# Graph attention edge stage: one addition ahead of the weighing, aggregation right behind the table products

## The chip, the cores and the metric

The kernel runs on one NeuronCore of one Trainium2 chip. The metric is the device time of one execution in microseconds (us), taken as the median over several runs.

## The reference, cut to what matters

One graph attention layer, a normalised attention with a quadratic feature map, and a gated mix of eight experts are added to a residual stream of 6250 nodes with 256 channels (8 heads of 32). The change lies in the graph layer alone, which works on 206,250 edges sorted by destination:

```python
h = (x @ W.T).reshape(n, H, D)
alpha = einsum('ehd,hd->eh', h[src], a_src) + einsum('ehd,hd->eh', h[dst], a_dst)
enc = relu(edge_attr @ edge_W.T + edge_b).reshape(-1, H, D)
alpha = alpha + sum(enc * h[dst], axis=-1)
alpha = where(alpha >= 0, alpha, 0.2 * alpha)
ex = exp(alpha - segment_max(alpha, dst)[dst])
out = segment_sum(h[src] * ex[..., None], dst) / segment_sum(ex, dst)
```

## The kernel before, in words

The stages follow one another: the start, two node stages, the edge stage (`stage_edges`, from line 1471), the combination and the experts. The edge stage walks over the edges in D = 452 turns. A turn is 512 edges: two groups (`sub` 0 and 1) of two tiles of 128. Eight turns are a window (`KW` = 8), so there are 56.5 windows; the text calls the turns of a window turn 0 to turn 7, which is `k` in the code. One softmax bookkeeping (segment maxima, a carry from window to window) is made for a whole window, while the window behind it is being read: at turn `tau` the scores of the edges of `tau` are made, and the edges of `tau - 11` (`LAG` = 11) are weighed and those of `tau - 12` added up.

Every engine has its own list of instructions, written out by hand for each turn, and takes it strictly in order. Semaphores tie the lists together. These are the lists of a turn:

- **TensorE** (from line 1756): `spread_out(tau)`, the table products (L1718, L1722), which overwrite the one accumulator `ps_d` and so wait until VectorE has multiplied the turn before. Then `encode(tau + 2)` (L1707), `reduce(tau - 1)` (L1735), two small products in turn 1 (L1776) and turn 2 (L1780), and `aggregate(tau - 12)` (L1753), which needs VectorE's two additions of the turn before, because it overwrites `ps_a`, and the weighed rows. In turn 3 the exponentials of the window are turned behind that (L1787, L1790). In turn 0 `reduce` comes right behind `spread_out`, with `add_src` (L1742), which completes the window's scores.
- **VectorE** (from line 2011): `multiply(tau)` (two L1923), in every second turn `spreader` (L1917), `weigh(tau - 11)` (L2005), `add(tau - 12, 0)` and `add(tau - 12, 1)` (L1998). The two additions go to rows of `sums` whose numbers are read at run time and may be the same row, so the second waits for the semaphore of the first. Pieces of the window's bookkeeping stand between: in turn 0 `scores` (L1929) and two scans, in turn 1 `chain_runs` and `carry_on`, in turn 2 `pick` to `shift` (L1961 to L1975). In turn 3 the weighing comes last, because it needs the window's weights (`a_made`).
- **ScalarE** (from line 1873): in turn 0 `leaked` (L1815), for which `scores` waits; in turn 3 `exponents`; then `rectify(tau + 2)` (L1797), which overwrites an encoding buffer and so waits for `reduce(tau - 1)`; `take_src` (L1808, two of them in turn 7); in turn 3 `factors` (L1838) and `by_edge` (L1852), which signals `a_made`; in turn 7 `starts` (L1821, L1822); `put_exps(tau - 11)` (L1858), which writes the weights into the gathered rows; `one_hot` (four L1866 and one L1868).
- **GpSimd** gathers 128 rows at a time (L1695), four gathers in three turns of four. The function `released` ties each to an event of the other engines' turns, one of them a `reduce`. **SyncE** loads tables, edge features and the rows of the fourth turn, each behind a semaphore.

`take_src` in ScalarE's list is the first to need the gathered rows.

Of the kernel before, what the change touches and what calls it, by code (L numbers as in the profile page):

```python
# [37 lines left out]
KW = 8  # L38
# [5 lines left out]
def wait(eng, sem, value):  # L44


    if not (isinstance(value, int) and value <= 0):
        eng.wait_ge(sem, value)
# [1422 lines left out]
def stage_edges(nc, dims, ins, keep, scr):  # L1471


    D, NW, NJ, T = dims["D"], dims["NW"], dims["NJ"], dims["T"]
# [3 lines left out]
    LAG = KW + 3  # L1478
# [6 lines left out]
    with ExitStack() as st:  # L1485
# [107 lines left out]
        with nc.Block() as block:  # L1593
# [104 lines left out]
            @block.tensor  # L1698
            def _(pe):
                pe.wait_ge(set_up, 1)  # L1700
                pe.wait_ge(c_in, 16 * 6)

                def encode(d):
                    pe.wait_ge(feat_in[d // 2 % RP], 16 * (d // 2 // RP + 1))
                    wait(pe, enc_made, d)
                    for c in range(2):
                        last = PE.matmul(ps_f[:, c, :], w_rows[:, c * P:(c + 1) * P], feat[:, d // 2 % RP, d % 2, :], start=True, stop=True)  # L1707
                    last.then_inc(enc_done, 1)

                def spread_out(d):  # L1710
                    u, v, x = d % RL, d // 2 % 2, d % 2
                    pe.wait_ge(hot_made, d // 2 + 1)
                    pe.wait_ge(table_in[u], 32 * (d // RL + 1))
                    for c in range(2):
                        wait(pe, prod_made[c], d)
                    for sub in range(2):
                        for c in range(2):
                            PE.matmul(ps_d[:, c, sub * GE:(sub + 1) * GE], table[c * 64:(c + 1) * 64, u, sub, C:HALF],  # L1718
                                      hot[c * 64:(c + 1) * 64, v, x, sub * GE:(sub + 1) * GE], start=(sub == 0), stop=False, skip_group_check=True)
                    for c in range(2):  # L1720
                        for sub in range(2):
                            last = PE.matmul(ps_d[:, c, sub * GE:(sub + 1) * GE], table[:, u, sub, c * P:(c + 1) * P],  # L1722
                                             hot[:, v, x, sub * GE:(sub + 1) * GE], start=False, stop=True, skip_group_check=True)
                        last.then_inc(spread[c], 1)

                def reduce(d):
                    w, k = win(d)
                    if k == 0:
                        wait(pe, sc_made, w)
                    for c in range(2):  # L1730
                        pe.wait_ge(prod_made[c], d + 1)
                    for c in range(2):
                        for sub in range(2):
                            b = 2 * c + sub
                            last = PE.matmul(ps_s[32 * b:32 * (b + 1), :], head_sum[:, 28 - 4 * k:60 - 4 * k], enc[:, d % 3, c, sub * GE:(sub + 1) * GE],  # L1735
                                             start=(k == 0), stop=False, skip_group_check=True)
                    last.then_inc(reduced, 1)

                def add_src(w):
                    pe.wait_ge(awin_made, min(D, KW * (w + 1)))  # L1740
                    for t in range(TG):
                        last = PE.matmul(ps_s[:, t * P:(t + 1) * P], a_win[:, t, :], keep["ident"][:], start=False, stop=True, skip_group_check=True)  # L1742
                    last.then_inc(x_done, 1)

                def aggregate(d):
                    w, k = win(d)
                    pe.wait_ge(weighed, d + 1)
                    pe.wait_ge(exps_put, d + 1)
                    pe.wait_ge(hote_made, d + 1)
                    wait(pe, added, 2 * d)  # L1750
                    for sub in range(2):
                        for t in range(TG):
                            last = PE.matmul(ps_a[t * WN:(t + 1) * WN, sub, 0:SRC_W], hot_e[:, d % 3, 2 * sub + t, :], rows[:, d % R, 2 * sub + t, :],  # L1753
                                             start=True, stop=True, skip_group_check=True)
                        last.then_inc(summed[sub], 1)

                encode(0)
                encode(1)
                for tau in range(D + LAG + 1):
                    w, k = win(tau)  # L1760
                    if tau < D:
                        spread_out(tau)
                    if k == 0 and 0 < w <= NW:
                        if tau <= D:
                            reduce(tau - 1)
                        add_src(w - 1)
                    if tau + 2 < D:
                        encode(tau + 2)
                    if k > 0 and tau <= D:
                        reduce(tau - 1)  # L1770
                    if k == 1 and 0 < w <= NW:
                        pe.wait_ge(ends_made, w)
                        wait(pe, weighed, tau - LAG)
                        wait(pe, a_made, w - 1)
                        wait(pe, fac_made, w - 2)
                        PE.matmul(ps_end, head_of[:], ends[:].rearrange("p a k -> p (a k)"), start=True, stop=True).then_inc(ends_done, 1)  # L1776
                    if k == 2 and 0 < w <= NW:
                        pe.wait_ge(carry_made, w)
                        wait(pe, weighed, tau - LAG)
                        PE.matmul(ps_c, head_row[:], carry[:], start=True, stop=True).then_inc(carry_done, 1)  # L1780
                    if tau >= LAG + 1:
                        aggregate(tau - LAG - 1)
                    if k == 3 and 0 < w <= NW:
                        pe.wait_ge(prob_made, w)
                        wait(pe, weighed, KW * (w - 1))
                        for t in range(TG):
                            PE.matmul(ps_p.rearrange("p (k s t x) -> p t k s x", s=2, t=TG, x=H)[:, t], run_f[:, t * P:(t + 1) * P], perm[:],  # L1787
                                      start=True, stop=True, skip_group_check=True)
                        pe.wait_ge(gain8_made, w)
                        PE.matmul(ps_g, one[0:H, 0:1].to_broadcast([H, P]), gain8[:], start=True, stop=True).then_inc(turned_, 1)  # L1790

            @block.scalar
            def _(act):
# [79 lines left out]
                for tau in range(D + LAG + 1):  # L1873
                    w, k = win(tau)
                    if k == 0 and 0 < w <= NW:
                        leaked(w - 1)
                    if k == 2 and 0 < w <= NW:
                        keep_run(w - 1)
                        fall(w - 1)
                    if k == 3 and 0 < w <= NW:  # L1880
                        exponents(w - 1)
                    if tau + 2 < D:
                        rectify(tau + 2)
                    if k > 0 and tau - 1 < D:
                        take_src(tau - 1)
                    if k == KW - 1 and tau < D:
                        take_src(tau)
                    if k == 3 and 0 < w <= NW:
                        if w > 1:
                            factors(w - 1)  # L1890
                        by_edge(w - 1)
                    if k == KW - 1 and tau + 1 < D:
                        starts(w + 1)
                    if 0 <= tau - LAG < D:
                        put_exps(tau - LAG)
                    if 0 <= tau - LAG + 1 < D:
                        one_hot(tau - LAG + 1)

            @block.vector
            def _(dve):  # L1900
# [109 lines left out]
                for tau in range(D + LAG + 1):  # L2010
                    w, k = win(tau)
                    if tau < D:
                        multiply(tau)
                    if k == 0 and 0 < w <= NW:
                        scores(w - 1)
                    if tau % 2 == 1 and tau + 3 < D:
                        spreader((tau + 3) // 2)
                    if tau < LAG:
                        V.memset(sums[:, tau * NZ:min(NJ, (tau + 1) * NZ), :], 0.0).then_inc(cleared, 1)
                    if tau == LAG:  # L2020
                        dve.wait_ge(cleared, 3 + LAG)
                    chain = k if 0 < w <= NW else KW
                    if chain == 1:
                        chain_runs(w - 1)
                    elif chain == 2:
                        pick(w - 1)
                    if 0 <= tau - LAG < D and chain != 3:
                        weigh(tau - LAG)
                    if chain == 0:
                        forwards(w - 1)  # L2030
                    elif chain == 1:
                        carry_on(w - 1)
                    elif chain == 2:
                        pick_sum(w - 1)
                    if tau >= LAG + 1:
                        add(tau - LAG - 1, 0)
                    if chain == 0:
                        back(w - 1)
                    elif chain == 2:
# [457 lines left out]
```

## Time and profile before

| what | value |
|---|---|
| median of 3 runs | 3786.54 us (3784.53 to 3795.11) |
| profiled execution | 3797.55 us, of which the span is 3795.2 us |
| VectorE busy over the span | 2749.3 us, 72% |
| TensorE (matmuls) busy | 3344.3 us, 88% |
| ScalarE busy | 2173.5 us, 57% |
| GpSimd busy | 1767.5 us, 47% |
| edge stage | from about 771 us to about 2640 us |

The shares of the span mix stages with different limits; the edge stage has to be read by itself. A row of the timeline gives the start in us from the span's start, the duration in us, the engine, the line, the operation with the tile written and the tiles read, and how many instructions are merged in it; brackets give the idle time ahead of it and what ended it. Two instructions of one engine can overlap by some 0.07 us where nothing holds the second.

### The profile page before, as it was taken

Reading aid. Unit: us, or ns where it says so; the run is one execution under the profiler, and the core shown is the slowest. Engines: PE = TensorE matmul, PEld = TensorE weight load, DVE = VectorE, ACT = ScalarE, POOL = GpSimd, SP = SyncE. Lnnn points to the kernel's source line nnn. Section 1 sums busy time; section 2 is a strip of 40 time slices with the busy share of each in tenths; the row PEclk is TensorE's granted clock in tenths of the full one; section 3 lists DMA queues with packets and bytes.
Section 4 is the critical chain, followed back from the end, with each engine's and each line's share of the span. In section 5 each row is a group of like instructions: output and inputs, shape, how many; then the busy total and the mean of one; then the engine's idle time right before and its main releaser. Section 6 shows DMA issues by size and latency. Waiting matters only on the chain. (4 is left out here: it accounts for less than half of the span.)

```text
span 3795.2 us, 73701 instructions
## 1 busy us (share of the span) xinstructions
PE 3344.3 (88%) x21975; PEld 1727.3 (46%) x21975; DVE 2749.3 (72%) x5414; ACT 2173.5 (57%) x5896; POOL 1767.5 (47%) x1851
## 2 busy tenths in 40 slices
PE   7999899968888888888888888886999999999999
PEld 5444333323333333333333333333566666666665
DVE  7899566679999999999999999997623333333333
ACT  3666465547777777777777777775333333333333
POOL 2677667567777777777777777772000000000000
PEclk9999999989999999999999999997589999999999
DMA  6677788877887787778777877774210000000000
GB/s 209 185 218 217 231 294 296 260 218 231 231 233 233 229 231 231 230 230 232 228 230 231 232 230 230 230 230 120 66 39 10 0 10 10 0 10 10 0 10 10
DMA packets 387332, 623.97 MB, mean 164 GB/s; under 512 B 82504, under 2 KB 258087, under 8 KB 386736
## 3 DMA queue, kind: packets, MB, share of 16 engines
q1 hardware_dynamic: 289410, 355.73, 30.0%
q0 software_dynamic: 90464, 252.97, 23.7%
q10 hardware_dynamic: 7104, 11.01, 0.9%
q8 instruction: 166, 2.72, 0.3%
q14 instruction: 188, 1.54, 0.1%
HBM read 521.26 MB, written 98.17 MB: 163 GB/s over the span
## 5 line engine op out<-in xcount | busy, mean ns | idle before, releaser
L1695 POOL DMA_INDIRECT s_rows<-scratch_src_rows,s_idx_w x1356 | 1293.2, 954 | 551.9 <-issue 276.1
L2369 DVE SCALAR_TENSOR_TENSOR kx_y_all<-e_ps_o,kx_gate,kx_y_all 128x256 f32 (+1 forms) x392 | 173.5, 480 | 685.2 <-PE e_ps_o L2424 685.2
L1753 PE MATMUL s_ps_a<-s_rows,s_hot_e 128*64 128x264 f32 x3616 | 512.2, 402 | 172.3 <-DVE ke_sums L1998 140.9
L1923 DVE SCALAR_TENSOR_TENSOR s_enc<-s_enc,s_a_dst,s_ps_d 128x512 f32<-128x512 f32 x904 | 630.5, 738 | 4.2 <-PE s_ps_d L1722 4.0
L1797 ACT ACTIVATE s_enc<-s_ps_f 128x1024 f32<-128x1024 f32 x452 | 460.1, 1018 | 254.4 <-PE s_ps_s L1735 208.8
L2005 DVE TENSOR_TENSOR s_rows<-s_rows,s_ps_x 128x1024 f32<-128x1024 f32 x452 | 545.0, 1206 | 2.0 <-ACT s_a_w L1852 2.0
L1866 ACT ACTIVATE s_hot_e<-k_iota_row,s_rel_w 128x64 f32<-128x64 f32 x1808 | 480.6, 339 | 1.9 <-PE s_ps_a L1753 1.8
L2383 ACT ACTIVATE ke_sums<-e_ps,kx_b,kx_g 128x448 f32<-128x448 f32 x224 | 162.1, 724 | 513.9 <-PE e_ps L2403 513.9
L1998 DVE TENSOR_TENSOR ke_sums<-s_ps_a,ke_sums 128x264 f32 x904 | 383.3, 424 | 80.2 <-DVE ke_sums L1998 62.6
L1753 PEld LDWEIGHTS s_ps_a<-s_rows,s_hot_e 128*64 128x64 f32 x3616 | 252.4, 138 | 391.7 <-issue 281.6
L2403 PE MATMUL e_ps<-kx_xT,ke_sums 128*128 (+1 forms) x896 | 348.9, 543 | 6.2 <-PEq L180 6.2
L2424 PE MATMUL e_ps_o<-ke_sums 128*128 128x256 f32 x1568 | 347.6, 379 | 0.0
L2413 PE MATMUL e_ps<-ke_sums 128*128 128x448 f32 x896 | 345.9, 539 | 0.0
L2424 PEld LDWEIGHTS e_ps_o<-ke_sums 128*128 128x128 f32 x1568 | 297.8, 190 | 58.6 <-issue 20.8
L1735 PE MATMUL s_ps_s<-s_enc,s_head_sum 128*32 128x256 f32 x3616 | 291.1, 394 | 0.0
L1707 PE MATMUL s_ps_f<-s_feat,k_w_rows 128*128 128x512 bf16 x904 | 272.6, 384 | 16.5 <-DMA s_feat<-scratch_step_parts 15.3
L1722 PE MATMUL s_ps_d<-s_hot,s_table 128*128 128x256 bf16 x1808 | 278.6, 277 | 0.0
L1196 POOL DMA_INDIRECT kn_x_all<-scratch_src_rows,m_idx x228 | 226.6, 994 | 104.6 <-issue 49.8
L1266 ACT ACTIVATE m_feats<-m_ps_s 124x896 f32<-124x896 f32 x224 | 193.3, 915 | 140.7 <-PE m_ps_s L1208 140.7
L2389 ACT ACTIVATE ke_sums<-e_ps,kx_b,kx_g 128x448 f32<-128x448 f32 x224 | 162.2, 724 | 174.6 <-PE e_ps L2413 174.6
L1718 PE MATMUL s_ps_d<-s_hot,s_table 64*128 64x256 bf16 x1808 | 179.4, 272 | 88.0 <-DVE s_enc L1923 78.3
L1035 POOL DMA_INDIRECT n_rows<-scratch_src_rows,n_idx x224 | 212.6, 949 | 90.2 <-issue 51.2
(278 smaller groups left out, 4499.4 us busy)
## 6 DMA issues: line engine op xcount, KB each, us to landing
s_table<-scratch_dst_parts SPq DMA_DIRECT2D x904, 96.0 KB
s_rows<-scratch_pre_rows SPq DMA_DIRECT2D x113, 528.0 KB, 3.7
s_relb<-scratch_rel_rows SPq DMA_DIRECT2D x226, 256.0 KB
scratch_pre_rows<-kn_x_all SPq DMA_DIRECT2D x57, 528.0 KB
scratch_pre_rows<-n_rows SPq DMA_DIRECT2D x56, 528.0 KB
s_rows<-scratch_src_rows,s_idx_w POOLq DMA_INDIRECT x1356
s_feat<-scratch_step_parts SPq DMA_DIRECT2D x226, 54.0 KB
s_pen_w<-scratch_pen_rows SPq DMA_DIRECT2D x228, 48.1 KB
```

The lines of the kernel that those rows point to most:

```text
L1695: pool.indirect_dma_start(out=rows[:, d % R, m, :], out_offset=None, in_=scr["src_table"], in_offset=bass.IndirectOffsetOnAxis(ap=idx_w[:, ...
L1722: last = PE.matmul(ps_d[:, c, sub * GE:(sub + 1) * GE], table[:, u, sub, c * P:(c + 1) * P], hot[:, v, x, sub * GE:(sub + 1) * GE], start= ...
L1735: last = PE.matmul(ps_s[32 * b:32 * (b + 1), :], head_sum[:, 28 - 4 * k:60 - 4 * k], enc[:, d % 3, c, sub * GE:(sub + 1) * GE], start=(k = ...
L1753: last = PE.matmul(ps_a[t * WN:(t + 1) * WN, sub, 0:SRC_W], hot_e[:, d % 3, 2 * sub + t, :], rows[:, d % R, 2 * sub + t, :], start=True, s ...
L1797: A.activation(enc[:, d % 3], ps_f[:], ACT.Relu).then_inc(enc_made, 1)
L1866: A.activation(hot_e[:, d % 3, m, :], keep["iota_row"][:, 0:WN], ACT.Abs, bias=rel_w[:, w % 2, k * TD + m:k * TD + m + 1]).then_inc(dist_m ...
L1923: V.scalar_tensor_tensor(out=enc[:, d % 3, c, :], in0=enc[:, d % 3, c, :], scalar=a_dst[:, c:c + 1], in1=ps_d[:, c, :], op0=ALU.add, op1=A ...
L1998: V.tensor_tensor(y, ps_a[:, sub, 0:SRC_W], y, ALU.add).then_inc(added, 1)
L2005: V.tensor_tensor(v, v, by.unsqueeze(3).to_broadcast([P, TD, H, HD]), ALU.mult).then_inc(weighed, 1)
L2403: last = nc.tensor.matmul(ps[q][:, 0:W], w["W1"][:, e, c, m * P:(m + 1) * P], keep["xT"][:, c, bass.ds(i * 2 * W + hf * W, W)], start=(c = ...
L2413: last = nc.tensor.matmul(ps[q][:, 0:W], w["W2"][:, e, c, m * P:(m + 1) * P], h1[:, c, hf * W:(hf + 1) * W], start=(c == 0), stop=(c == 1))
L2424: last = nc.tensor.matmul(ps_o[q][:, r, :], h2[:, c, b * P:(b + 1) * P], w["Wo"][:, e, c, :], start=(c == 0), stop=(c == 1))
```

## The change

VectorE's list of a turn now has the first addition ahead of the weighing and the second behind it; in turn 3 the spreader stands between the additions and the weighing stays last. TensorE's `aggregate` comes right behind `spread_out` (and the small products of turns 1 and 2), with `encode` and `reduce` behind it. ScalarE's `put_exps` moves ahead of `rectify`, except in turn 3. No instruction is added or removed, and the functions called are the same.

```diff
 TensorE
                         add_src(w - 1)
-                    if tau + 2 < D:
-                        encode(tau + 2)
-                    if k > 0 and tau <= D:
-                        reduce(tau - 1)
                     if k == 1 and 0 < w <= NW:
...
                     if tau >= LAG + 1:
                         aggregate(tau - LAG - 1)
+                    if tau + 2 < D:
+                        encode(tau + 2)
+                    if k > 0 and tau <= D:
+                        reduce(tau - 1)
                     if k == 3 and 0 < w <= NW:
 ScalarE
                         exponents(w - 1)
+                    if k != 3 and 0 <= tau - LAG < D:
+                        put_exps(tau - LAG)
                     if tau + 2 < D:
                         rectify(tau + 2)
...
-                    if 0 <= tau - LAG < D:
+                    if k == 3 and 0 <= tau - LAG < D:
                         put_exps(tau - LAG)
 VectorE
-                    if tau % 2 == 1 and tau + 3 < D:
+                    chain = k if 0 < w <= NW else KW
+                    if tau % 2 == 1 and tau + 3 < D and chain != 3:
                         spreader((tau + 3) // 2)
...
-                    if 0 <= tau - LAG < D and chain != 3:
-                        weigh(tau - LAG)
+                    if tau >= LAG + 1:
+                        add(tau - LAG - 1, 0)
                     if chain == 0:
                         forwards(w - 1)
                     elif chain == 1:
                         carry_on(w - 1)
                     elif chain == 2:
                         pick_sum(w - 1)
-                    if tau >= LAG + 1:
-                        add(tau - LAG - 1, 0)
+                    elif chain == 3 and tau % 2 == 1 and tau + 3 < D:
+                        spreader((tau + 3) // 2)
+                    if 0 <= tau - LAG < D and chain != 3:
+                        weigh(tau - LAG)
                     if chain == 0:
                         back(w - 1)
...
                     if tau >= LAG + 1:
                         add(tau - LAG - 1, 1)
```

## Rows read from the trace of the kernel before

**Rows 1.** Table by stretch: us, busy time of each engine (instructions), clock, DMA

```profile
1600.00:1800.00 200.00, 163.63 (x1375) 76.87 (x1374) 191.71 (x345) 150.67 (x461) 141.20 (x149) 1.00 0.80 231
```

**Rows 2.** Waits of VectorE, 830 to 2595 us: total us, times, longest

```profile
DVE ke_sums L1998 <- DVE ke_sums L1998: 61.7, 289, 0.6
DVE ke_sums L1998 <- issue: 8.6, 39, 0.6
```

**Rows 3.** Timeline of VectorE: end of a turn 2, then its turn 3

```profile
1822.07 0.42 DVE L1998 TENSOR_TENSOR ke_sums<-s_ps_a,ke_sums 128x264 f32 x1
...
1823.27 1.40 DVE L1923 SCALAR_TENSOR_TENSOR s_enc<-s_enc,s_a_dst,s_ps_d 128x512 f32<-128x512 f32 x2
...
1824.98 0.42 DVE L1998 TENSOR_TENSOR ke_sums<-s_ps_a,ke_sums 128x264 f32 x1
1825.61 0.43 DVE L1998 TENSOR_TENSOR ke_sums<-s_ps_a,ke_sums 128x264 f32 x1 [0.21 <-DVE ke_sums L1998]
1825.96 1.21 DVE L2005 TENSOR_TENSOR s_rows<-s_rows,s_ps_x 128x1024 f32<-128x1024 f32 x1
```

**Rows 4.** Costliest groups: count, then busy us, mean ns, idle before

```profile
L1695 POOL DMA_INDIRECT s_rows<-scratch_src_rows,s_idx_w x1356 | 1293.2, 954 | 551.9 <-issue 276.1
```

**Rows 5.** Timeline of TensorE: its turn 3

```profile
1821.02 0.59 PE L1707 MATMUL s_ps_f<-s_feat,k_w_rows 128*128 128x512 bf16 x2
1821.54 0.64 PE L1735 MATMUL s_ps_s<-s_enc,s_head_sum 128*32 128x256 f32 x8
1822.64 1.11 PE L1753 MATMUL s_ps_a<-s_rows,s_hot_e 128*64 128x264 f32 x8 [0.46 <-DVE ke_sums L1998]
1823.85 0.71 PE L1787 MATMUL s_ps_x<-s_perm,s_run_f 128*128 128x128 f32 x4
1824.49 0.38 PE L1790 MATMUL s_ps_x<-s_gain,s_one 8*128 8x8 f32 x2
```

**Rows 6.** Timeline of ScalarE: the same turn 3, up to the window's weights

```profile
1824.80 0.23 ACT L1808 COPY s_a_win<-s_rows 128x32 f32<-128x32 f32 x1
1824.94 0.35 ACT L1838 ACTIVATE s_fac<-s_ps_x,s_first 128x8 f32<-128x8 f32 x1
1825.19 0.34 ACT L1852 COPY s_a_w<-s_ps_x 128x256 f32<-128x256 f32 x1
```

**Rows 7.** Timeline of VectorE: last addition of turn 6, turn 7, turn 0

```profile
1837.89 0.43 DVE L1998 TENSOR_TENSOR ke_sums<-s_ps_a,ke_sums 128x264 f32 x1 [0.21 <-DVE ke_sums L1998]
1838.24 1.39 DVE L1923 SCALAR_TENSOR_TENSOR s_enc<-s_enc,s_a_dst,s_ps_d 128x512 f32<-128x512 f32 x2
...
1842.07 1.40 DVE L1923 SCALAR_TENSOR_TENSOR s_enc<-s_enc,s_a_dst,s_ps_d 128x512 f32<-128x512 f32 x2
1843.38 0.42 DVE L1929 TENSOR_TENSOR s_sc<-s_ps_s,s_run_f 128x256 f32<-128x256 f32 x1
```

**Rows 8.** Timeline of TensorE: its turn 7

```profile
1836.36 0.40 PE L1718 MATMUL s_ps_d<-s_hot,s_table 64*128 64x256 bf16 x4 [0.20 <-DVE s_enc L1923]
...
1837.66 0.64 PE L1735 MATMUL s_ps_s<-s_enc,s_head_sum 128*32 128x256 f32 x8
1838.47 1.11 PE L1753 MATMUL s_ps_a<-s_rows,s_hot_e 128*64 128x264 f32 x8 [0.18 <-DVE ke_sums L1998]
```

**Rows 9.** Timeline of ScalarE: its turn 7, then turn 0

```profile
1838.42 1.02 ACT L1797 ACTIVATE s_enc<-s_ps_f 128x1024 f32<-128x1024 f32 x1 [1.04 <-PE s_ps_s L1735]
1839.34 0.38 ACT L1808 COPY s_a_win<-s_rows 128x32 f32<-128x32 f32 x2
...
1839.91 0.24 ACT L1858 COPY s_rows<-s_a_w 128x32 f32<-128x32 f32 x1
1840.02 1.07 ACT L1866 ACTIVATE s_hot_e<-k_iota_row,s_rel_w 128x64 f32<-128x64 f32 x4
1841.12 0.51 ACT L1868 ACTIVATE s_hot_e<-s_hot_e,s_one 128x256 f32<-128x256 f32 x1
1841.97 0.38 ACT L1815 ACTIVATE s_run_f<-s_ps_s 128x256 f32<-128x256 f32 x1 [0.34 <-PE s_ps_s L1742]
```

More of the change, by code:

```diff
@@ L2021, in _ @@
                         dve.wait_ge(cleared, 3 + LAG)
-                    chain = k if 0 < w <= NW else KW
                     if chain == 1:
```

## The prediction

> **What bounds the kernel now.** I read the table by stretch first, in the middle of the edge stage: of 200 us VectorE is busy for 191.71, TensorE for 163.63, ScalarE for 150.67 and GpSimd for 141.20, with TensorE's granted clock at 1.00, its upper level of 2.4 GHz [rows 1]. Only VectorE has no room, so its list of instructions sets the length of a turn and the others wait for it. What it does lose the view of waits tells: the second addition of a turn waits for the first, 61.7 us in 289 cases, and 39 more of the same length (8.6 us) are put down to issue [rows 2]; together 328 waits of 0.21 us. The timeline shows one: the additions start 0.63 us apart (1824.98, 1825.61), while the instruction behind an addition that does not wait for it starts after 0.35 us (1825.61 to 1825.96) [rows 3]. So a pair costs 0.28 us too much: 0.21 as idle time and 0.07 as the overlap that two unheld instructions have. GpSimd's 1356 gathers are four in three turns of four, which makes 452 turns, 56.5 windows [rows 4]. In turns 0 and 2 something already stands between the additions, so six turns in eight pay: 6 x 56.5 = 339, of which the view has 328.
>
> **The change, part by part.** No instruction is added or taken away, so all is in order and waits.
>
> *VectorE.* Weighing (in turn 3 the spreader) between the additions covers the wait: 328 x 0.28 = 92 us less. The ends are 328 x 0.21 = 69, if the overlap does not come back, and 339 x 0.28 = 95. The cover needs the first half of the aggregation when the multiplications end, 1.31 us into a turn (1842.07 to 1843.38) [rows 7]. Aggregation starts 0.23 us into the turn (1838.47 against 1838.24) [rows 7, 8], and even the whole of its 1.11 us is over at 1.34: its first half is in time, and if both halves were needed 0.03 us would be lost. That is what the move on TensorE is worth.
>
> *TensorE.* Before, encode and reduce ran while VectorE was weighing, and only the aggregation stood behind the last addition. Now all three stand behind it, as program order has the aggregation first and the aggregation waits for that addition. What an encode costs is 0.52 us to the next instruction (1821.02 to 1821.54), 0.07 less than its own 0.59 [rows 5]. No row has an unheld instruction behind an aggregation; I take its 1.11 us less the same 0.07, so 1.04, between 1.11 (no overlap) and 0.97 (twice as much). Reduce takes 0.64 less 0.07, so 0.57. In the seven other turns this lateness meets slack; in two places I find that it does not.
>
> Turn 3 (times from the start of VectorE's turn 3, 1823.27). The last addition of turn 2 starts at -1.20 [rows 3] and the aggregation at -0.63, as before. Then encode at 0.41, reduce at 0.93, and the turning of the exponentials (L1787) at 1.50, where it was at 0.58 [rows 5]. Its second part starts 0.64 later, at 2.14, and ends at 2.52. ScalarE: rectify starts 0.76 after a reduce has (1837.66 to 1838.42) [rows 8, 9], at 1.69; take_src 0.92 later, as 1838.42 to 1839.34 [rows 9], at 2.61; factors 0.14 later at 2.75, by_edge 0.25 later at 3.00, ending at 3.34 [rows 6]. The weighing waits for by_edge. VectorE came to it at 2.69 (1825.96) and now comes 0.28 earlier, at 2.41. Stall: 0.93 us. Behind it only VectorE's next multiplication is queued, and TensorE's aggregation of turn 4 waits for the weighing too, so nothing hides it.
>
> Turns 7 and 0 (times from the start of turn 7, 1838.24). Aggregation at 0.23, encode at 1.27, reduce at 1.79, rectify at 2.55, where it was at 0.18 [rows 9]. From there ScalarE's own list has no gap: rectify to the last one_hot instruction took 2.70 (1838.42 to 1841.12), of which put_exps had 0.11 (1839.91 to 1840.02), now gone; so 5.14, and after 0.51 less 0.07 the list comes to leaked, at 5.58. Before, leaked started at 3.73 and waited 0.34 for TensorE [rows 9]; that product is no bound now (take_src ends at 3.85, and add_src with its 0.7 us follows). Leaked takes 0.38: 5.96. VectorE asks for it in scores, which was 5.14 into this stretch (1843.38) [rows 7] and is now 0.28 earlier, 4.86. Stall: 1.10 us.
>
> The plain turns. TensorE's round is 1.04 + 0.52 + 0.57 + 0.78 (table products: 1836.36 to 1837.66 less the encode's 0.52) [rows 8] = 2.91. A turn with a spreader was 3.83 (1838.24 to 1842.07) [rows 7] and becomes 3.55; without it 3.15, since the spreader takes 0.40 (1823.27 to 1824.98 less 1.31) [rows 3]. The table products start at 0.23 + 1.04 + 0.52 + 0.57 = 2.36, and their first half is there at about 3.0 to 3.2. Turn 6, the one without spreader or bookkeeping, may lose 0.1: 0 to 6 us in all; I take 0.
>
> *ScalarE's put_exps* goes into the wait ahead of rectify (1.04 us in [rows 9]; put_exps is 0.24 long); it brings the 0.11 counted above. *Queues:* GpSimd's gathers that wait for a reduce are let go some 2.4 us later within the turn, but take_src, which needs their rows, stands behind a rectify that waits for a reduce itself and moves as far; GpSimd is 141 of 200 us busy. SyncE's load of features waits for an encode three turns ahead of the use. Without this cover ScalarE would wait for rows; that is a rival below.
>
> **Sum.** 57 windows x (0.93 + 1.10) = 116 us more, 92 less: +24 us. The profiled execution took 3797.55 us (its span 3795.2), so 3822; the median of the runs is 11 us lower, 3786.54, and that gives 3811. Ends: an overlap of 0.14 takes 8 off and 95 instead of 92 saves 3 more, so +13; no overlap adds 8, a signal's travel to VectorE of 0.07 at each stall (as from TensorE's 1824.87 to ScalarE's 1824.94 [rows 5, 6]) adds 8, turn 6 adds 6 and a saving of 69 adds 23, of which I take about half together: +47. The likeliest case's own range is 3798 to 3842.
>
> The Trainium skill, "VectorE: DVE Perf Modes", section "The DRAIN you can't avoid", speaks against the saving: a flush follows every VectorE operation, and a semaphore between two operations costs nothing extra. By that the sum would be +116. The trace does not agree: 0.63 us from an addition to the addition that waits for it, 0.35 to an instruction that does not [rows 3].
>
> **The rivals.**
> 1. *One of the two stalls is not there* (faster). Turn 0 decides: leaked was ready 1.03 us before scores needed it (3.73 + 0.38 against 5.14) [rows 7, 9], so if ScalarE comes to leaked less than 0.75 us later than before, VectorE never sees it. It would need a rectify that reduce does not hold; against it speaks the bracket, which names reduce for 1.04 us. Without turn 0's stall 3786.5 - 92 + 53 = 3748, without turn 3's 3757.
> 2. *Neither is there* (faster): 3786.5 - 92 = 3695. VectorE's lists alone speak for it; both walks above against it.
> 3. *Both are smaller*, 0.2 to 0.3 us each, since starts of waiting instructions are known to 0.05 us and the walks have some eight steps: within 11 us of before.
> 4. *The gathers are late* (slower): they are let go 2.4 us later and ScalarE's take_src waits for rows after all. If half of that reaches VectorE once a window, 57 x 1.2 = 68 more: 3879. For it: GpSimd's list is long, 141 of 200 us [rows 1]; against it: take_src moves as far as the releases.
> 5. *The pair keeps its 0.63 us* (slower): what the wait covers is a flush that any following instruction pays, so nothing is saved: 3786.5 + 116 = 3903. Against it, the 0.35 us above.
> 6. *TensorE's clock falls* (slower). TensorE has to idle through the stall of turn 0, on top of the pause in which its turn 1 waits for the end of VectorE's turn 0 (L1776). At 1.2 GHz a round of 2.91 us would be 5.8, against a turn of 3.15, so one such turn a window costs 2.7 x 57 = 151 us: 3937. The granted clock of 1.00 through all windows of the stretch, with their shorter pauses, speaks against it [rows 1]. The Trainium skill, "TensorE: Matmul & The Clock Gate", section "HAM oscillation - how this bites in real kernels", tells of kernels whose clock falls in the pauses between bursts of products.
>
> **How the numbers follow.** The forecast (two stalls outweigh the saving) has 0.56, rival 1 0.11, rival 2 0.07, rival 3 0.18, rivals 4, 5 and 6 0.04, 0.02 and 0.02. The range of 3745 to 3845 holds the forecast, rival 3 and rival 1 and leaves 0.15 out. About 0.3% (11 us) is what a measurement of this kernel can tell from no change. Faster: 0.11 + 0.07 = 0.18. Same: 0.18. Slower: 0.56 + 0.04 + 0.02 + 0.02 = 0.64.
>
> **What would show it.** In the profile after, VectorE's waits for its own addition (L1998) should be gone; new ones should stand at the weighing (L2005), for by_edge (L1852), about 0.9 us in some 56 cases, and at scores (L1929), for leaked (L1815), about 1.1 us in as many; ScalarE's wait before rectify should end about 2.5 us into a plain turn. VectorE's busy time should not change. I am wrong on the first step if additions still stand 0.63 us apart or wait for TensorE, on the others if L2005 or L1929 do not wait.

## The result: 3.6% slower, in the direction forecast and nearly six times as far

The changed kernel takes 3927.0 us (median; 3919.1 to 3946.4) against 3789.4 us for the kernel before on the same chips: a ratio of 1.036, 95% interval 1.034 to 1.038, or 137 us more. Forecast were 24 us more (3811 against 3786.5), in a range up to 3845, so the time lies far outside. The profiled execution of the changed kernel is the shortest of its eleven (3906.8 us, span 3904.4), and that of the kernel before is longer than its median, so the rows below hold 109 us of the 137. The shortest has the highest mean granted clock, 0.946, and the longest (3946.4 us) the lowest, 0.932.

The profile after, first the same table by stretch as [rows 1]: us, busy time of TensorE's products, TensorE's weight loads, VectorE, ScalarE and GpSimd (instructions), TensorE's granted clock, DMA share and GB/s.

```profile
1600.00:1800.00 200.00, 164.66 (x1281) 69.78 (x1282) 180.64 (x328) 141.41 (x434) 133.84 (x140) 0.94 0.75 217
```

VectorE has fallen from 191.71 us busy to 180.64 of 200: it waits now. And the granted clock reads 0.94 where it read 1.00. The second number is the one to stop at. Then the waits of VectorE after, 830 to 2695 us (line numbers of VectorE are 2 higher than before; total us, times, longest):

```profile
DVE s_sc L1931 <- ACT s_run_f L1815: 59.4, 52, 2.0
DVE s_rows L2007 <- ACT s_a_w L1852: 42.7, 51, 1.8
DVE s_enc L1925 <- PE s_ps_d L1722: 36.2, 44, 1.8
DVE s_enc L1925 <- ACT s_enc L1797: 17.7, 15, 1.9
DVE ke_sums L2000 <- issue: 8.9, 55, 0.5
```

The 61.7 us that an addition waited for an addition [rows 2] are gone. In their place stand the two waits of the forecast: scores for leaked, 59.4 us in 52 cases, 1.14 each (forecast 1.10), and the weighing of turn 3 for by_edge, 42.7 us in 51 cases, 0.84 each (forecast 0.93). The third and fourth row were not forecast: the multiplication waits for table products and for rectify, 54 us. Where these come from, TensorE's waits show; first the largest at this place before (830 to 2595 us), then the same wait after (830 to 2695):

```profile
PE s_ps_x L1776 <- DVE s_ends L1944: 75.9, 55, 1.5
```

```profile
PE s_ps_x L1772 <- DVE s_ends L1946: 145.4, 54, 3.0
```

It is the product on the ends in turn 1, which waits for the end of VectorE's turn 0: a pause of 1.38 us before, of 2.69 after. Now the same pause in two windows of the changed kernel, in the table by stretch, turn 0 and turn 1 of each, the window that starts at 1737.15 first, then the one that starts at 1805.26:

```profile
1737.15:1743.13 5.98, 3.39 (x29) 1.54 (x22) 4.90 (x11) 5.00 (x18) 4.46 (x6) 1.00 0.94 292
1743.13:1747.05 3.92, 3.42 (x30) 1.52 (x30) 3.92 (x9) 1.24 (x3) 1.76 (x3) 1.00 0.37 110
...
1805.26:1812.23 6.97, 3.43 (x30) 1.54 (x22) 4.97 (x10) 5.17 (x18) 5.33 (x6) 1.00 0.90 271
1812.23:1817.01 4.78, 4.62 (x28) 1.57 (x28) 3.88 (x10) 1.06 (x3) 1.83 (x2) 0.64 0.24 67
```

In the first window the clock stays at 1.00 and turn 1 takes 3.92 us. In the second it is 0.64 over turn 1, which means most of the turn at the lower of the two levels, 1.2 GHz, and turn 1 takes 4.78. TensorE's timeline shows what that does, first in the window without a fall, then in the one with it:

```profile
1743.26 0.22 PE L1772 MATMUL s_ps_x<-s_ends,s_head_of 128*8 128x32 f32 x2 [2.67 <-DVE s_ends L1946]
1743.47 1.11 PE L1753 MATMUL s_ps_a<-s_rows,s_hot_e 128*64 128x264 f32 x8
1744.52 0.60 PE L1707 MATMUL s_ps_f<-s_feat,k_w_rows 128*128 128x512 bf16 x2
1745.05 0.64 PE L1735 MATMUL s_ps_s<-s_enc,s_head_sum 128*32 128x256 f32 x8
1745.62 0.39 PE L1718 MATMUL s_ps_d<-s_hot,s_table 64*128 64x256 bf16 x4
...
1812.36 0.23 PE L1772 MATMUL s_ps_x<-s_ends,s_head_of 128*8 128x32 f32 x2 [2.74 <-DVE s_ends L1946]
1812.61 1.23 PE L1753 MATMUL s_ps_a<-s_rows,s_hot_e 128*64 128x264 f32 x8
1813.77 1.04 PE L1707 MATMUL s_ps_f<-s_feat,k_w_rows 128*128 128x512 bf16 x2
1814.74 1.08 PE L1735 MATMUL s_ps_s<-s_enc,s_head_sum 128*32 128x256 f32 x8
1815.75 0.61 PE L1718 MATMUL s_ps_d<-s_hot,s_table 64*128 64x256 bf16 x4
```

Both pauses are 2.7 us long. Behind the second one encode and reduce take 1.04 and 1.08 us instead of 0.60 and 0.64, and the table products of turn 2 start 3.39 us behind the product on the ends instead of 2.36. VectorE's turn 2 waits for them, and for a rectify that stands behind the late reduce.

Cut at VectorE's first multiplication of each turn, windows 2 to 54 of the two profiled executions have these mean lengths in us:

```
turn            0     1     2     3     4     5     6     7    window
before        4.73  4.10  4.56  3.82  3.91  3.92  3.44  3.83   32.32
after         6.23  4.65  4.61  4.72  3.78  3.56  3.20  3.56   34.32
after - before +1.50 +0.55 +0.05 +0.90 -0.13 -0.36 -0.24 -0.27  +2.00
```

The turns 5 to 7 have their 0.28 us back, or nearly, turns 0 and 3 pay the two stalls, and turn 1, where the forecast has 0.28 less, is 0.55 longer. 40 of these 53 windows hold a stretch at the lower clock; they take 34.74 us on the mean, the 13 others 33.04. Most of the lower clock lies in turn 1, some in turn 4 (11 windows). The kernel before has no such stretch in any of the 53.

### The profile page after: what moved, and what is told of

Its sections match the earlier page's. It is cut to its first block and busy times, and to the rows that moved or that the text cites. A ratio compares the mean times of both kernels' runs of the same rounds, so it can differ in the third digit from the quotient of the medians.

```text
span 3904.4 us, 73700 instructions
## 1 busy us (share of the span) xinstructions
PE 3445.5 (88%) x21975; PEld 1690.6 (43%) x21975; DVE 2750.1 (70%) x5414; ACT 2173.4 (56%) x5896; POOL 1778.2 (46%) x1851
## 5 line engine op out<-in xcount | busy, mean ns | idle before, releaser
L1753 PE MATMUL s_ps_a<-s_rows,s_hot_e 128*64 128x264 f32 x3616 | 557.2, 431 | 140.4 <-DVE ke_sums L2000 84.9
L1925 DVE SCALAR_TENSOR_TENSOR s_enc<-s_enc,s_a_dst,s_ps_d 128x512 f32<-128x512 f32 x904 | 630.9, 738 | 60.2 <-PE s_ps_d L1722 40.5
L1707 PE MATMUL s_ps_f<-s_feat,k_w_rows 128*128 128x512 bf16 x904 | 298.8, 415 | 17.8 <-DMA s_feat<-scratch_step_parts 16.2
L1735 PE MATMUL s_ps_s<-s_enc,s_head_sum 128*32 128x256 f32 x3616 | 305.3, 411 | 0.0
L1722 PE MATMUL s_ps_d<-s_hot,s_table 128*128 128x256 bf16 x1808 | 288.0, 284 | 0.0
L2417 PEld LDWEIGHTS e_ps<-ke_sums 128*128 128x128 f32 x896 | 170.2, 190 | 166.5 <-issue 166.5
```

What stands on the lines that cost most here:

```text
L1925: V.scalar_tensor_tensor(out=enc[:, d % 3, c, :], in0=enc[:, d % 3, c, :], scalar=a_dst[:, c:c + 1], in1=ps_d[:, c, :], op0=ALU.add, op1=A ...
L2417: last = nc.tensor.matmul(ps[q][:, 0:W], w["W2"][:, e, c, m * P:(m + 1) * P], h1[:, c, hf * W:(hf + 1) * W], start=(c == 0), stop=(c == 1))
```

## The experiments

Two theories for the loss beyond the two stalls stood at first. Theory A: the longer pause lets TensorE's clock fall, and the slow products behind it make the turns longer. Theory B: the clock falls in time that is idle anyway, and something else is late. Ratios below are against the kernel before, measured along with each run.

**VectorE's part alone** (e1_vec), **and with ScalarE's** (e9_vec_act). The edit is the VectorE hunks of the change, with the order of before on TensorE; the second has ScalarE's hunks too.

> VectorE's part of the change alone; TensorE and ScalarE keep the order of before. Both theories: the pair of additions no longer waits, and the two stalls at the weighing of turn 3 and at scores do not come, since encode and reduce are back in the time in which VectorE weighs. 328 x 0.28 = 92 us less: about 3697 us, granted clock 1.00 in the edge stage; up to 3730 if GpSimd's list of gathers becomes the bound. If instead the first addition now waits for the aggregation (the reason for which the change moved it), some 0.2 us a turn comes back and the time is 3780 or more.

> VectorE's and ScalarE's part of the change, TensorE in the order of before. ScalarE's part frees 0.11 us of its list behind rectify, where VectorE does not wait: 3702 us as e1_vec, within 8. If the weights put early let the aggregation start sooner, 5 to 15 us less.

Measured: 3701.6 us, ratio 0.976 (0.974 to 0.978), and 3696.0 us, 0.975 (0.973 to 0.977). The two intervals overlap, so ScalarE's part by itself is worth nothing that can be told. The table by stretch of e1_vec, and all that VectorE's waits list from 830 to 2500 us:

```profile
1600.00:1800.00 200.00, 172.94 (x1448) 80.52 (x1448) 198.11 (x366) 157.83 (x485) 150.31 (x157) 0.99 0.83 241
```

```profile
DVE ke_sums L1998 <- PE s_ps_a L1753: 2.1, 4, 0.5
DVE ke_sums L1998 <- issue: 1.6, 10, 0.2
DVE s_sc L1929 <- ACT s_run_f L1815: 1.4, 4, 0.5
```

VectorE is busy for 198.11 of 200 us. The saving is 3793.2 - 3701.6 = 91.6 us, the term of the sum to within 1 us. And the first addition waits for the aggregation four times in this stretch, each time in a window in which the clock fell (four of 53): the move on TensorE, made so that the aggregation is there in time, was not needed. GpSimd's list did not become the bound.

**TensorE's part alone** (e2_pe): the TensorE hunks, VectorE and ScalarE as before.

> TensorE's part of the change alone; VectorE and ScalarE keep the order of before. Nothing is saved at the additions. The stalls at the weighing of turn 3 and at scores are each 0.28 us smaller than in the changed kernel, as VectorE comes that much later: 0.65 and 0.9 us. Stalls alone: 3793 + 57 x 1.55 = 3881 us. With the clock that falls in the longer pause (some 70 to 100 us by e5_pause and by the changed kernel's windows): 3950 to 3985 us.

Measured: 3922.3 us, ratio 1.034 (1.032 to 1.036), lower than expected: the two stalls are there (60.2 us in 51 cases, 37.9 in 47, from 830 to 2600 us), but the clock fell in 13 of 53 windows only. So this part alone costs 128 us, and the whole change costs about the same although it saves 92 at the additions: there the clock falls in 40 windows. The aggregation also waits for `put_exps` here (69.0 us, 103 times), which the whole change puts earlier in ScalarE's list and for which its TensorE never waits; so this run is not just the whole change without the saving.

**The pause alone** (e5_pause): the kernel before, with encode and reduce moved in turn 1 only.

```diff
-                    if tau + 2 < D:
+                    if k != 1 and tau + 2 < D:
                         encode(tau + 2)
-                    if k > 0 and tau <= D:
+                    if k > 1 and tau <= D:
                         reduce(tau - 1)
...
                         aggregate(tau - LAG - 1)
+                    if k == 1:
+                        if tau + 2 < D:
+                            encode(tau + 2)
+                        if tau <= D:
+                            reduce(tau - 1)
```

> The kernel before, but in turn 1 alone TensorE has encode and reduce behind the product on the ends and the aggregation. This makes the pause 1.1 us longer and adds no stall in turns 3 and 0. Theory A: the granted clock falls below 1.00 in the edge stage and the time rises by 30 to 90 us. Theory B: VectorE's list still sets the time, 3785 to 3797 us.

Measured: 3896.9 us, ratio 1.027 (1.025 to 1.029). One turn in eight, no stall in turns 0 and 3, and 104 us. The table by stretch and TensorE's waits, 830 to 2695 us:

```profile
1600.00:1800.00 200.00, 166.61 (x1286) 71.67 (x1286) 179.13 (x323) 138.80 (x425) 133.20 (x137) 0.91 0.73 212
```

```profile
PE s_ps_x L1776 <- DVE s_ends L1949: 129.3, 54, 2.7
PE s_ps_d L1718 <- DMA s_table<-scratch_dst_parts: 54.8, 54, 2.6
PE s_ps_f L1707 <- DMA s_feat<-scratch_step_parts: 38.8, 46, 1.7
```

The pause is 2.39 us and the clock 0.91, as theory A has it. But TensorE also waits for tables and features, which it never did before, so theory A is not alone.

**The same with the pause filled** (e8_pausefill). Six products whose results are overwritten unread stand in the pause:

```diff
                     if k == 1 and 0 < w <= NW:
+                        pe.wait_ge(sc_made, w)
+                        for _ in range(6):
+                            PE.matmul(ps_s[:, 0:P], keep["ident"][:], keep["ident"][:], start=True, stop=True, skip_group_check=True)
                         pe.wait_ge(ends_made, w)
```

> The kernel with the longer pause in turn 1 alone (e5_pause, 3897 us, granted clock 0.91 in a window of 200 us) with the six idle products of e3_fill in that pause. Theory A (the clock that falls is the whole loss of 104 us there): clock back at 1.00 and 3793 to 3810 us. Theory B (the later encode and reduce of turn 1 are late for something, and the clock is a by-product): 3880 to 3900 us.

Measured: 3828.2 us, ratio 1.009 (1.007 to 1.011). 69 of the 104 us are back, and in 53 windows no turn 1 holds a stretch at the lower clock any more. 34 us stay. The waits for loads stay as well, and so do falls of the clock in turn 4 (29 windows; 22 in e5_pause). TensorE from 830 to 2600 us, then SyncE:

```profile
PE s_ps_d L1718 <- DMA s_table<-scratch_dst_parts: 55.3, 53, 2.4
PE s_ps_f L1707 <- DMA s_feat<-scratch_step_parts: 35.7, 45, 1.8
```

```profile
SPq L1609 <- ACT s_hot_e L1868: 258.2, 55, 5.0
```

```profile
SPq L1609 <- ACT s_hot_e L1876: 450.2, 53, 8.6
```

The middle row is SyncE's of the kernel before (830 to 2595 us), the last that of e8_pausefill (830 to 2600). L1609 is the load of a window's distances (`load_dist`), which SyncE has in its list in turn 3 and which waits for the one_hot of turn 1 on ScalarE. That one_hot stands behind rectify, and so behind the reduce that was moved. Theory C: this load holds the tables behind it back.

**With that load moved as well** (e11_pausefill_dist), from turn 3 to turn 6 of SyncE's list:

```diff
-                    if k == 3:
+                    if k == 6 or (d == D - 1 and k < 6):
                         load_dist(w)
```

> e8_pausefill (3828 us) with SyncE's load of the distances of a window moved from turn 3 to turn 6 of its list; it is used a window later. In e8_pausefill SyncE waits there for ScalarE's one_hot of turn 1, which reduce has made late, and TensorE waits 55.3 us in 53 cases for tables, with the clock falling in turn 4. Theory C (that load holds back the tables behind it, and the 34 us left over before are this): 3794 to 3803 us, granted clock 1.00. Theory B (encode and reduce of turn 1 are late for something else): 3820 to 3830.

Measured: 3793.1 us against 3789.4, ratio 1.0004 (0.9992 to 1.0015). No window of 53 has a fall of the clock, and TensorE waits for no load. So the 104 us of e5_pause are two things, and no third that these runs can tell (the interval ends at 6 us): 69 us the clock behind the pause, 35 us tables that a blocked SyncE brings late, with the falls that they cause. The split is by this order; the load was not moved without filling the pause.

**The changed kernel with the pause filled** (e3_fill), and **with a shorter pause** (e4_turn1: in turn 1 encode and reduce ahead of the product on the ends, as before).

> The changed kernel with six more products of 128x128 f32 on TensorE in turn 1, in the pause in which it waits for the end of VectorE's turn 0; their results are overwritten unread. Theory A (the pause lets the clock fall to 1.2 GHz and the slow products behind it make the turns longer): granted clock near 1.00, every window about 32.8 us as in the changed kernel's windows without a fall, time 3789 + 57 x 0.55 = 3820 us, up to 3835. Theory B (the clock falls in idle time and costs nothing; stalls and late loads are the whole loss): 3927 us as the changed kernel, within 15 us, or more.

> The changed kernel, but in turn 1 alone TensorE has encode and reduce ahead of the product that waits for the end of turn 0, as before. The pause becomes 1.1 us shorter. Theory A: the clock falls more seldom or not at all, 3820 to 3880 us. Theory B: turn 1 has no stall of its own, so 3915 to 3930 us.

Measured: 3851.3 us, 1.015 (1.013 to 1.017), and 3859.7 us, 1.018 (1.016 to 1.020). Both theories' numbers for e3_fill missed; it lies nearer to A. Filling gives back 0.021 of the ratio, 81 us, and the shorter pause nearly as much (0.019), though in e4_turn1 17 of 53 windows still hold a fall. In e3_fill the clock is 0.99 between 1000 and 2400 us, and no turn 1 of the 53 windows holds a fall. What is left is in VectorE's waits, 830 to 2640 us:

```profile
DVE s_sc L1934 <- ACT s_run_f L1818: 64.6, 53, 3.0
DVE s_rows L2010 <- ACT s_a_w L1855: 50.8, 54, 1.0
DVE ke_sums L2003 <- issue: 8.6, 53, 0.5
```

The second stall reads 0.94 us on the mean, as the walk has it (0.93). The first reads 1.22, near the walk's 1.10, but by luck: in 28 of 53 windows it is 0.91 to 1.02 us, less than the walk, and in the 25 others 1.10 to 3.0. In each of these 25 TensorE's `add_src` waits for `take_src`, and in 18 of them `take_src` waits for gathered rows; the two rows, 830 to 2640 us:

```profile
PE s_ps_s L1742 <- ACT s_a_win L1811: 16.0, 26, 2.1
```

```profile
ACT s_a_win L1811 <- DMA s_rows<-scratch_src_rows,s_idx_w: 10.6, 18, 2.0
```

What the first stall has above 0.94 us is 15 us in all. Together the stalls are 115 us; less 92 saved, that is 23 of the 58 us that e3_fill is slower than before. The third row of the waits is new: the addition behind scores, with 0.16 us in 53 cases, 9 us. Each of these three waits also loses the overlap of 0.07 us that the prediction counted at the additions; by that, an estimate, 160 x 0.07 = 11 us more. Seven windows still have a fall, nearly all of it in turn 4, and are 1.43 us longer than the rest: 10 us. About 5 us stay without a name.

**One stall taken away at a time** (e6_turn3, e7_turn7: e3_fill with encode and reduce ahead of the aggregation in turn 3, or in turn 7).

```diff
+                    if k == 3:
+                        if tau + 2 < D:
+                            encode(tau + 2)
+                        if tau <= D:
+                            reduce(tau - 1)
                     if tau >= LAG + 1:
                         aggregate(tau - LAG - 1)
```

> The changed kernel with the idle products (e3_fill, 3851 us), and in turn 3 alone encode and reduce ahead of the aggregation as before. Walk of turn 3: the turning of the exponentials starts at about 0.8 us instead of 1.50, by_edge is over at about 2.4 to 2.6, and the wait of the weighing, 50.8 us in 54 cases, goes but for 0.1 to 0.2 each: 42 to 48 us less, 3803 to 3809. If the wait comes from elsewhere, 3840 to 3851.

> The changed kernel with the idle products (e3_fill, 3851 us), and in turn 7 alone encode and reduce ahead of the aggregation as before. Walk of turn 7: rectify starts at about 1.2 us into the turn instead of 2.55, so scores finds leaked ready and the wait of 64.6 us in 53 cases goes; the first addition of turn 7 may wait 0.2 us for the aggregation. 57 x 1.0 = 57 us less, 3794 us. If the wait at scores has another cause (late gathered rows in take_src), it stays and the time is 3840 to 3851.

Measured: 3827.3 us, 1.010 (1.008 to 1.012), and 3841.7 us, 1.013 (1.011 to 1.015). Each edit acts on the wait that it names, and each gives back less than expected. With turn 3 restored the weighing waits 27.4 us instead of 50.8, 0.54 each: the expected 0.1 to 0.2 left too little. With turn 7 restored scores waits 16.3 us instead of 64.6, but the first addition of turn 7 now waits for the aggregation, which comes that much later; VectorE's waits in e7_turn7, 830 to 2600 us:

```profile
DVE s_rows L2015 <- ACT s_a_w L1860: 46.4, 51, 1.0
DVE ke_sums L2008 <- PE s_ps_a L1753: 34.0, 54, 0.7
DVE s_sc L1939 <- ACT s_run_f L1823: 16.3, 28, 1.2
```

The 48 us gone at scores are 34 us at the addition. Half an order is no cure.

**SyncE's load in the changed kernel** (e10_dist), and with the pause filled (e12_fill_dist).

> The changed kernel (3927 us) with the same move in SyncE's list. Theory C: turns 3 and 4, on the mean 4.72 and 3.78 us, come to their medians of 4.57 and 3.60, so 57 x 0.33 = 19 us less, 3908 us; the fall of the clock in turn 1 stays. If SyncE's list is no part of the loss: 3922 to 3932.

> The changed kernel with the idle products (e3_fill, 3851 us) and the same move in SyncE's list, so that of the loss the two stalls of the walk and late gathers are left. The walk: 3793 + 57 x (0.94 + 1.22 - 1.68) = 3820 us with the waits as e3_fill has them; turn 0 is on the mean 0.2 us longer than its median, by late gathers, which adds 12: 3832. By theory C e3_fill loses 57 x (0.12 + 0.03) = 9 us in turns 4 and 5, so 3842 if nothing else goes.

Measured: 3918.3 us, 1.034 (1.032 to 1.037), and 3862.7 us, 1.018 (1.015 to 1.022). Neither interval is clear of the kernel without the move (1.036 and 1.015), so in the changed kernel, whose window is longer anyway, the late load costs nothing that these runs can tell. Theory C holds for the kernel before with a longer pause; for this one it is not shown. In e12_fill_dist the clock fell in turn 4 in 12 windows of 53 instead of 7; why these vary is open.

## Why the prediction was wrong, by its own steps

- *The saving at the additions, 92 us*: right, 91.6 us in e1_vec.
- *The cover by TensorE's move, worth 0.03 us*: the runs agree that it is worth next to nothing, but what follows was not said: the move could be left out. Without it the addition waits four times from 830 to 2500 us.
- *The walk of turn 3*: right in mechanism and size, 0.93 against 0.94 us with the pause filled. Aggregation to encode was taken as 1.04 us and is 1.05 (1743.47 to 1744.52 above).
- *The walk of turns 7 and 0*: right in mechanism, 0.16 us too long: the stall is 0.94 us where the rows are in time. The mean of 1.22 comes near 1.10 only because late rows lengthen it.
- *TensorE's clock stays at 1.00*: this step failed, and it is most of the miss. A falling clock stood as rival 6, with a chance of 0.02 and a price of 151 us; against it stood that the clock had been 1.00 through shorter pauses. That was no evidence for a longer pause, and the length of the new one was not worked out. The pause of before and the walk's own terms give it: without encode and reduce in front of the product on the ends, 1.38 + 0.52 + 0.57 = 2.47 us. Measured are 2.39 in e5_pause, which has no stall in turn 0, and 2.69 in the changed kernel. The rival looked for the added pause in the stall of turn 0, but there TensorE is late itself: its `add_src` starts 0.51 us into turn 0 (1840.60 against 1840.09), where before it started 0.85 us ahead of it (1841.22 against 1842.07). With the pause filled the loss is 81 us smaller, about half the rival's price, as the clock fell in 40 windows of 53 and a fall cost 1.4 to 1.7 us instead of 2.7.
- The Trainium skill, "TensorE: Matmul & The Clock Gate", section "HAM oscillation — how this bites in real kernels", tells of a kernel whose clock falls in its waits between bursts of products, so that the next burst starts slow. The trace agrees in kind (0.64 over turn 1 behind a pause of 2.74 us).
- *The sum of +24 us*: it misses without the clock too. With the pause filled the kernel takes 3851 us, above the range. The stalls less the saving are 23 us there; terms that the sum put at nothing are most of the rest: the addition that starts late behind scores (9 us), the overlap lost at each wait (11 us, an estimate) and the falls left in turn 4 (10 us).
- *SyncE is three turns ahead*: wrong as an argument. Its load of features was looked at, its load of distances behind ScalarE's one_hot of turn 1 was not; that wait went from 258 us to 541 us. In the changed kernel this did not show in the time, in e5_pause it was worth 35 us.
- *GpSimd's releases move with take_src*: right in half of the windows only. Before, from 830 to 2595 us, take_src never waits for gathered rows; in the changed kernel it does 20 times (7.5 us), and in e3_fill such windows lengthen the stall at scores by 15 us. Rival 4, with a chance of 0.04 and 68 us, is there at about a fifth of its price.
- *The rule that a flush makes the wait free* (the Trainium skill, "VectorE: DVE Perf Modes", section "The DRAIN you can't avoid"): given 0.02 as rival 5, and rightly little. Between two additions the wait cost 0.28 us, 91.6 us in the run.
- *The range*: its upper end of 3845 left all of rival 6 out. Even with the 81 us that only the runs gave, 3811 + 81 = 3892 is 35 us short. Two slips lie in the sums: +13 and +47 on 3786.5 are 3800 and 3834, not 3798 and 3842, and rival 6's 3937 leaves out the +24.

The version worth keeping is the change without its TensorE part: 3696 us with ScalarE's part, 3702 without, 2.4 to 2.5% faster than before.

## What to carry to other kernels

When an order is changed on an engine that is not the bound, what counts is which waits its work used to fill: encode and reduce cost nothing while VectorE was weighing, and cost two stalls and TensorE's clock once they stood behind a wait, and a blocked load queue in e5_pause. Work out the longest pause of TensorE before and after a change as a number of its own, next to the critical path; a longer one is a warning, if no proof. And try the halves of a change alone: here one half was worth 2.4% and the other, with ScalarE's list as before, lost 3.4%.

## What the runs showed of the hardware that was not expected

TensorE's granted clock fell to its lower level behind pauses of 2.7 us in 40 windows of 53 and not in the 13 others, whose pauses are as long (2.67 us at 1743.26, no fall; 2.74 us at 1812.36, a fall), while the kernel before, with pauses of 1.38 us at that place, held 1.00 through every window. The length of this pause alone does not decide: with 2.55 us the clock falls there in 13 windows of 53 (e2_pe), with 2.39 us in 44 (e5_pause), with 1.5 to 1.7 us in four of e1_vec, and with 1.2 us still in 14 windows from turn 0 to turn 2 (e4_turn1). What else counts is open. Six products of 128x128 with no use, 1.5 us of TensorE's time, kept the clock up behind that pause in every window, and made the changed kernel 2% faster.

The addition behind scores starts 0.58 us after scores where scores had to wait, in the changed kernel and in e3_fill (medians). In e1_vec, whose VectorE has the same list, it is 0.33 us, as scores seldom waits there. So the extra 0.25 us come with the stall. A load of the row number (0.34 us of VectorE's sequencer in the trace of before) stands between the two in the list; that it is this which waits behind the stall was not tried.
